# GpSimd takes X's low parts in a fixed list, VectorE sums the coefficients of the step polynomial

## The chip, the cores and the metric

One Trainium2 chip, all 8 cores, each a full copy of the program on its own rotation of the batches. The time is the device time of the slowest core in microseconds (us). Before the change the median of 3 runs was 187.93 us (187.89 to 188.22). Each core has five engines with their own instruction queues, which work in order and wait for each other through semaphores: TensorE (PE, with its weight loads PEld), VectorE (DVE), ScalarE (ACT), GpSimd (POOL) and SyncE (SP, which issues the transfers).

## The reference, cut to what matters

`x` is (16, 512, 128), `adj` (512, 512), all float32. Two layers, each followed by a layer norm of `x + layer(x)`:

```python
# layer 0: graph convolution with two batch norms over all 16 x 512 rows
A_norm = A + eye;  deg = A_norm.sum(0) + A_norm.sum(1) - diagonal(A_norm)
A_hat  = A_norm * dinv[:, None] * dinv[None, :]          # dinv = rsqrt(deg)
agg    = einsum('nm,bmd->bnd', A_hat, features)
h      = relu(batchnorm(agg @ W1.T + b1, g1, be1))       # 256 hidden
out    = batchnorm(h @ W2.T + b2, g2, be2)
# layer 1: 8 Euler steps
h = x @ fc_in_w.T + fc_in_b
for _ in range(8):
    f = alph * 0.5 * (adj @ h - h) + h @ w_eff - h + x0  # w_eff = w * clip(d) @ w.T
    h = h + f / 8
```

The batch norms need the statistics of all 16 batches, so each core computes layer 0 up to the second batch norm for all of them, and the rest for its own two.

## The kernel before, in words

Every float32 product that needs full accuracy is split: a high part (rounded to the matmul's format by ScalarE or VectorE) and a low part, the difference. A product is then three matmuls (line 945: high by high, and each high by the other's low). Low parts are subtractions of two tiles in on-chip memory (SBUF); they are what this change moves between engines.

The 8 Euler steps are one polynomial in two commuting matrices: P = adj with rows scaled by c (A_n scaled by c_n gives `Pn_32`, its transpose is A_T scaled by `c_row`), and R, the powers of dt times w_eff (`R_pow`, made in four groups, `r_power(0..3)` on TensorE, `r_powers` on VectorE, `r_low` on GpSimd line 326). The coefficient matrices `G_32` are stored from TensorE's products F by ScalarE (`f_store`, line 479), and then 36 terms are added, (m, k) with m + k < 8: a constant times R_pow[m] into slot k. GpSimd does it, scaling into a temporary `g_tmp` (line 363, 36 operations) and adding whole slices of slots (line 373, 15 operations). At the end come `G_hi` on ScalarE (line 506) and `G_lo` on GpSimd (line 385).

**The aggregation stage**, about 16 to 88 us, runs over batches b = 0 to 15 and is written out by hand on each engine, interleaved with the preparation of the matrices for layer 1:

- TensorE: `aggregate(b)` (12 matmuls: X's high and low part of batch b by A_hat's), then `hidden(b-1)` (6 matmuls by W1), so that b alternates between two buffers; r_power(2) after aggregate(1), r_power(3) after hidden(1), and from b = 4 to 9 an `f_mul` after the hidden product. The first f_mul waits for all four `r_low` (R_ready 4), r_power(3) for the first three.
- VectorE: `agg_scale(b)` (line 698, out of PSUM), statistics of a batch before (line 706), `agg_low(b)` (line 702), statistics, `x_low(b+2)` (line 667, X's low part, which aggregate(b+2) waits for); at b = 4 and 8 `add_diagonal` (line 717, 4 operations on 128x128), at b = 3 `row_factor`.
- ScalarE: `agg_high(b)` (463), `z_store` of batch b-1 twice (470), `x_high(b+2)` (442), then f_store, and at b = 5 and 9 the high parts of P (`p_high`, `pt_high`).
- GpSimd: X's low part of batch 0 (333), the diagonal of A_T (339), r_low(1), r_low(2), the scaling of Pn (347), r_low(3), `Pn_lo` (351) when it is there, the scaling of A_T by c_row (356), the 51 operations of the coefficient sums, `PT_lo` (382), G_lo (385), W2_32 (390). None of these depends on a batch, and all follow each other as they come.
- SyncE: X comes through a ring of four buffers, refilled when X_lo of the batch is made.

Behind it TensorE squares P (`p_square`, 18 matmuls of it before the next stage, waiting for `Pn_ready` and `PT_ready`), while VectorE (lines 751 to 765) and ScalarE make the batch norm's scale and shift. Then **the project stage**: per pair j of batches ScalarE's ReLU (528), high parts on VectorE (787) and ScalarE (532), low parts on VectorE (790) and GpSimd (395), two output products on TensorE; the last batch's h_lo is GpSimd's too (398). Lines 804 to 810 are the second batch norm's scale and shift. After that come layer 1 and the output.

Of the kernel before, what the change touches and what calls it, by code (L numbers as in the profile page):

```python
# [42 lines left out]
def gnn_core(nc, x, adj_t, adj, vectors, weights, out):  # L43
# [12 lines left out]
    with ExitStack() as ctx:  # L56
# [107 lines left out]
        b_lo = at("b_lo", 86, [P, P], F32R)  # L164
        g_tmp = at("g_tmp", 87.5, [P, STEPS, D])
        assert base + 207.5 * 1024 <= nc.sbuf_usable_end
# [14 lines left out]
        def sem(name):  # L181
# [11 lines left out]
        dve_link = sem("dve_link")  # L193
        pool_link = sem("pool_link")

# [12 lines left out]
            "wTd_ready", "R_mm", "R_hi_ready", "R_ready", "fb_hi_ready", "fb_ready"))  # L208
        F_mm, F_evac, G_sum_ready, G_hi_ready, G_ready = (sem(n) for n in (
            "F_mm", "F_evac", "G_sum_ready", "G_hi_ready", "G_ready"))  # L210
# [3 lines left out]
        X_hi_ready, X0_split, X_split, agg_done, ag32_ready, ag_hi_ready, agg_split = (sem(n) for n in (  # L214
            "X_hi_ready", "X0_split", "X_split", "agg_done", "ag32_ready", "ag_hi_ready", "agg_split"))
        z_done, z_stored, z_read, bn1_var, bn1_sd, bn1_ready = (sem(n) for n in (
# [98 lines left out]
        def _(pool):  # L315
# [14 lines left out]
            for t in range(T):  # L330
                if t == 2:

                    pool.tensor_tensor(X_lo[:, 0], x_tile(0), X_hi[:, 0].bitcast(F32), ALU.subtract).wait_op(
                        X_hi_ready, 1, GE).then_inc(X0_split, 1)
# [5 lines left out]
            r_low(1)  # L340
            r_low(2)


            pool.wait_ge(c_ready, 1)
            pool.wait_ge(adj_in, 16)
            for t in range(T):
                pool.tensor_scalar(Pn_32[:, t], A_n[:, t], c_n[:, t:t + 1], 1.0, ALU.mult, ALU.mult).then_inc(
                    P_scaled, 1)
            r_low(3)
            for t in range(T):  # L350
                pool.tensor_tensor(Pn_lo[:, t], Pn_32[:, t], Pn_hi[:, t].bitcast(F32),
                                   ALU.subtract).wait_op(Pn_hi_ready, t + 1, GE).then_inc(Pn_ready, 1)
            pool.wait_ge(Ah_ready, T)
            pool.wait_ge(c_row_ready, 1)
            for t in range(T):
                pool.tensor_tensor(A_T[:, t], A_T[:, t], c_row[:], ALU.mult).then_inc(P_scaled, 1)

            pool.wait_ge(F_evac, STEPS + 1)
            link = 0
            for m in range(STEPS):  # L360
                for k in range(STEPS - m):
                    coef = DT * comb(m + k, k) + (1.0 if k == 0 and m == 0 else 0.0)
                    scaled = pool.tensor_scalar(g_tmp[:, g_slot(k)], R_pow[:, m], coef, 1.0, ALU.mult, ALU.mult)  # L363
                    if m and k == 0:

                        scaled.wait_op(pool_link, link, GE)
                scaled.then_inc(pool_link, 1)
                link += 1

                for parity in range(min(2, STEPS - m)):  # L370
                    top = max(k for k in range(STEPS - m) if k % 2 == parity)
                    slots = slice(g_slot(top), g_slot(parity) + 1)
                    added = pool.tensor_tensor(G_32[:, slots], G_32[:, slots], g_tmp[:, slots],  # L373
                                               ALU.add).wait_op(pool_link, link, GE)
                added.then_inc(pool_link, 1)
                link += 1
            pool.wait_ge(pool_link, link)
            pool.sem_inc(G_sum_ready, 1)


            for t in range(T):
# [3 lines left out]
            pool.tensor_tensor(G_lo[:], G_32[:], G_hi[:].bitcast(F32), ALU.subtract).wait_op(  # L385
                G_hi_ready, 1, GE).then_inc(G_ready, 1)
# [46 lines left out]
        def _(act):  # L433
# [39 lines left out]
            def f_store(i):  # L473

                act.wait_ge(F_mm, i + 1)
                for m in range(3 * (i % 3), 3 * (i % 3) + 3):
# [27 lines left out]
            for b in range(B):  # L504
                if b == B - 1:
                    act.activation(G_hi[:], G_32[:], ACT.Copy).wait_op(G_sum_ready, 1, GE).then_inc(G_hi_ready, 1)
                if b < B - 1:
                    agg_high(b)
                if b >= 1:
                    for f in range(FH):  # L510
                        z_store(b - 1, f)
                if b + 2 < B:
                    x_high(b + 2)
                if F_FROM <= b < F_FROM + 6:
                    f_store(b - F_FROM)
                if b == PN_FROM:
                    p_high()
                if b == PT_FROM:
                    pt_high()

            z_store(B - 1, 0)
# [96 lines left out]
        def _(dve):  # L618
# [46 lines left out]

            def x_low(b):
                dve.tensor_tensor(X_lo[:, b % 2], x_tile(b), X_hi[:, b % 2].bitcast(F32), ALU.subtract).wait_op(
                    X_hi_ready, b + 1, GE).then_inc(X_split, 1)
# [3 lines left out]
            x_low(1)  # L672
            for t in range(T):
# [38 lines left out]

            def add_diagonal(tile, factor, before, ready):

                for t in range(T):
                    part = tile[:, t, t * P:(t + 1) * P]
                    dve.scalar_tensor_tensor(out=part, in0=ident[:], scalar=factor[:, t:t + 1], in1=part, op0=ALU.mult,
                                             op1=ALU.add).wait_op(P_scaled, before + t + 1, GE).then_inc(ready, 1)

# [4 lines left out]
            for b in range(B - 1):  # L724
# [13 lines left out]
                if b == 3:  # L738
                    row_factor()
                if b == PN_FROM - 1:  # L740
                    add_diagonal(Pn_32, c_d, 0, Pn_32_ready)
                if b == PT_FROM - 1:
                    add_diagonal(A_T, c_dn, T, PT_32_ready)
            z_stats(B - 3, 1)
# [192 lines left out]
        def _(pe):  # L937
# [39 lines left out]
            def aggregate(b):  # L977
# [6 lines left out]
                for t in range(T):  # L984
                    k = slice(t * D, (t + 1) * D)
                    hi, lo = ((Ah_hi_ready, t + 1), (Ah_ready, t + 1)) if b == 0 else (
                        (X_split, b) if t == 0 else None, None)
                    last = split_mm(bank[b % 2], X_hi[:, b % 2, k], X_lo[:, b % 2, k], Ah_hi[:, t], Ah_lo[:, t],
                                    t == 0, t == T - 1, hi=hi, lo=lo, late="m")
# [276 lines left out]
```

## Time and profile before

| what | us |
|---|---|
| median of 3 runs | 187.93 |
| profiled execution, span of the slowest core (core 3) | 184.3 |
| spans of the eight cores | 182.9 to 184.3 |
| TensorE busy | 163.9 |
| VectorE busy | 140.2 |
| ScalarE busy | 95.8 |
| GpSimd busy | 85.8 |

The span runs from the first to the last instruction of one profiled execution on the slowest core; the page gives no other time for it. Engines are named PE, PEld, DVE, ACT, POOL and SP in the rows, lines are those of the kernel. The line of busy tenths cuts the span into 40 slices of 4.6 us. A busy engine may still be waiting inside an instruction: a row's duration holds the wait for a port of the memory, while a wait for a semaphore shows as idle time before the row.

### The profile page before, as it was taken

To read this page: it belongs to the slowest core of one execution; us is meant where nothing else is said; L and a number is where in the kernel's file an instruction comes from. 1 tells how busy PE (TensorE), PEld (TensorE's weight loads), DVE (VectorE), ACT (ScalarE), POOL (GpSimd) and SP (SyncE) were. 2 spreads that over 40 slices of the span, in tenths; PEclk is the share of its full clock that TensorE was granted. 3 is DMA by queue.
4 is the path that set the end of the run, shared out by engine and by line. 5 is a ranking of instruction groups with operands and counts; after the bars stand their busy time and mean duration, and the time that the engine had idled before them with its cause. 6 is when DMAs were issued, how large, how long until landed. Compare 5 with 4: busy or idle time off the path is not lost.

```text
span 184.3 us, 2527 instructions; the slowest of 8 cores (182.9 to 184.3 us)
## 1 busy us (share of the span) xinstructions
PE 163.9 (89%) x831; PEld 134.0 (73%) x831; DVE 140.2 (76%) x278; ACT 95.8 (52%) x188; POOL 85.8 (47%) x120
## 2 busy tenths in 40 slices
PE   4659999999999999999079999899898999999990
PEld 3446868888888888886066766466667999999980
DVE  0189889998899979988977999997897822424674
ACT  2577335457755675550719999901666311111323
POOL 3042170200999999998970566337689100000001
PEclk9999999999999999999759999999999999999997
DMA  5798012212125000000000000000000000000003
GB/s 87 153 378 254 12 62 59 57 57 57 57 62 164 7 0 0 0 4 0 0 0 2 0 0 0 2 4 0 0 0 0 4 0 0 4 0 0 0 4 114
DMA packets 3900, 7.38 MB, mean 40 GB/s; under 512 B 432, under 2 KB 1072, under 8 KB 3760
## 3 DMA queue, kind: packets, MB, share of 16 engines
q1 hardware_dynamic: 3888, 7.22, 13.8%
q8 instruction: 7, 0.11, 0.3%
q14 instruction: 5, 0.04, 0.1%
HBM read 6.69 MB, written 0.52 MB: 39 GB/s over the span
## 4 chain that ended last, share of the span: by engine, by line
PE 56%; DVE 29%; ACT 6%; DMA 4%; issue 3%; SPq 0%; DVEq 0%; ACTq 0%
PE banks L945 50%; DMA A_T<-adj_t 4%; ACT zT L528 3%; DVE h_lo L790 3%; DVE st L768 3%; DVE h_hi L787 3%; PE banks L1089 2%; DVE x L840 1%; DVE small L760 1%; DVE Ah_lo L674 1%; DVE A_sum L651 1%; DVE ag_lo L702 1%; PE banks L1001 1%; DVE st_y L922 1%; ACT x_hi L572 1%
## 5 line engine op out<-in xcount | busy, mean ns | idle before, releaser
L945 PE MATMUL banks<-Ah_hi,X_hi 128*128 128x512 f32 x64 | 25.2, 393 | 0.0
L945 PE MATMUL banks<-Ah_lo,X_hi 128*128 128x512 f32 x64 | 25.0, 391 | 0.0
L945 PE MATMUL banks<-Ah_hi,X_lo 128*128 128x512 f32 x64 | 24.9, 389 | 0.0
L463 ACT ACTIVATE ag_hi<-ag 128x512 fp32r<-128x512 f32 x15 | 9.5, 635 | 25.6 <-DVE ag L698 25.6
L528 ACT ACTIVATE zT<-zT,small 128x1024 f32<-128x1024 f32 (+1 forms) x20 | 19.9, 1057 | 4.8 <-DVE small L762 4.8
L706 DVE BATCH_NORM_STATS2 st<-zT 128x6 f32<-128x512 f32 x28 | 19.0, 681 | 0.0
L594 ACT ACTIVATE V_hi<-V 128x256 fp32r<-128x256 f32 x16 | 6.4, 418 | 22.6 <-DVE V L891 22.6
L945 PE MATMUL banks<-V_hi,P_hi 128*128 128x256 f32 x64 | 18.1, 283 | 0.0
L945 PE MATMUL banks<-V_hi,P_lo 128*128 128x256 f32 x64 | 18.1, 283 | 0.0
L945 PE MATMUL banks<-V_lo,P_hi 128*128 128x256 f32 x64 | 18.1, 283 | 0.0
L429 POOL TENSOR_SCALAR y_out<-y_out,mv_y,rs_y 128x128 f32<-128x128 f32 x1 | 0.8, 787 | 37.2 <-DVE rs_y L924 37.2
L702 DVE TENSOR_TENSOR ag_lo<-ag,ag_hi 128x512 fp32r<-128x512 f32 x15 | 14.3, 953 | 4.1 <-ACT ag_hi L463 3.0
L470 ACT ACTIVATE zT<-banks 128x512 f32<-128x512 f32 x32 | 17.2, 591 | 0.0
L395 POOL TENSOR_TENSOR h_lo<-zT,h_hi 128x512 fp32r<-128x512 f32 x6 | 9.8, 1630 | 12.3 <-ACT h_hi L532 10.7
L891 DVE TENSOR_TENSOR V<-banks,ZB 128x256 f32<-128x256 f32 x12 | 4.9, 425 | 13.8 <-PE banks L945 13.8
L373 POOL TENSOR_TENSOR G<-G,g_tmp 128x384 f32<-128x384 f32 (+3 forms) x15 | 14.3, 975 | 0.7
L326 POOL TENSOR_TENSOR R_lo<-R_pow,R_hi 128x128 fp32r<-128x128 f32 (+2 forms) x4 | 3.4, 850 | 23.4 <-DVE R_hi L645 23.4
L945 PEld LDWEIGHTS banks<-Ah_lo,X_hi 128*128 128x128 f32 x64 | 12.0, 188 | 3.1 <-DVE Ah_lo L674 0.2
L363 POOL TENSOR_SCALAR g_tmp<-R_pow 128x128 f32<-128x128 f32 x36 | 13.5, 388 | 1.6
L945 PEld LDWEIGHTS banks<-Ah_hi,X_lo 128*128 128x128 f32 x64 | 12.0, 188 | 2.2
L945 PEld LDWEIGHTS banks<-Ah_hi,X_hi 128*128 128x128 f32 x64 | 12.0, 188 | 2.1
L945 PE MATMUL banks<-h_hi,W_hi 128*128 128x512 f32 x22 | 12.7, 575 | 0.0
(203 smaller groups left out, 484.2 us busy)
## 6 DMA issues: line engine op xcount, KB each, us to landing
X_ring<-x SPq DMA_DIRECT2D x14, 256.0 KB, 3.1
A_T<-adj_t SPq DMA_DIRECT2D x4, 256.0 KB, 7.2
A_n<-adj SPq DMA_DIRECT2D x1, 1024.0 KB, 10.5
X_own<-x SPq DMA_DIRECT2D x2, 256.0 KB, 3.9
out<-y_out SPq DMA_DIRECT2D x4, 128.0 KB, 1.8
raw<-weights SPq DMA_DIRECT2D x1, 320.0 KB, 8.7
vec<-vectors SPq DMA_DIRECT2D x1, 73.5 KB, 4.0
```

What stands on the lines that cost most here:

```text
L363: scaled = pool.tensor_scalar(g_tmp[:, g_slot(k)], R_pow[:, m], coef, 1.0, ALU.mult, ALU.mult)
L373: added = pool.tensor_tensor(G_32[:, slots], G_32[:, slots], g_tmp[:, slots], ALU.add).wait_op(pool_link, link, GE)
L395: pool.tensor_tensor(h_lo[j % SLOTS][:, 2], zT[:, 1, 2 * j + 1], h_hi[j % SLOTS][:, 2].bitcast(F32), ALU.subtract).wait_op(h_hi1, n + 1, G ...
L463: act.activation(ag_hi[:, b % 2], ag_32[:, b % 2], ACT.Copy).wait_op(ag32_ready, b + 1, GE).then_inc(ag_hi_ready, 1)
L470: act.activation(zT[:, f, b], z_bank(b, f), ACT.Copy).wait_op(z_done, FH * b + f + 1, GE).then_inc(z_stored, 1)
L528: act.activation(z, z, ACT.Relu, bias=t1[:, f:f + 1], scale=s1[:, f:f + 1]).then_inc(h_ready, 1)
L594: act.activation(V_hi[:, i % 2, t], V_32[:, t], ACT.Copy).wait_op(V_sum, T * i + t + 1, GE).then_inc(V_hi_ready, 1)
L702: dve.tensor_tensor(ag_lo[:, b % 2], ag_32[:, b % 2], ag_hi[:, b % 2].bitcast(F32), ALU.subtract).wait_op(ag_hi_ready, b + 1, GE).then_inc ...
L706: return dve.bn_stats(st1[:, f, b], zT[:, f, b]).wait_op(z_stored, FH * b + f + 1, GE)
L768: dve.bn_stats(st2[:, 2 * j + e], o_bank(j, e)).wait_op(o_done, 2 * j + e + 1, GE).then_inc(o_read, 1)
L787: dve.tensor_copy(hi, z).wait_op(h_ready, relu_count(j, 0, 2), GE).then_inc(h_hi0, 1)
L945: done = pe.matmul(dst, w, m, start=begin, stop=end, skip_group_check=shared)
```

## The change

It does the following:

- VectorE no longer makes X's low parts from batch 2 on. It takes that of batch 0 (from GpSimd) and keeps that of batch 1.
- GpSimd runs one list over b = 0 to 13: in each batch `x_low(b+2)` first, and behind it r_low(2) and the first piece of A_T's scaling (b = 1), two pieces (b = 2), the fourth and r_low(3) (b = 3), two of Pn_lo (b = 4, 5), two of PT_lo (b = 6, 7). From b = 8 to 13 it has only x_low.
- Pn's scaling goes to ScalarE (`pn_scale`, b = 1 and 2). `p_high` and `pt_high` come at b = 4 and 5 (5 and 9 before), `add_diagonal` at b = 3 and 4 (4 and 8 before).
- The coefficient sums go to VectorE: 36 operations (scale and add in one) at the end of its batches 7 to 14, five or four each. `G_hi` stands at the end of ScalarE's loop, and `G_lo` in GpSimd's queue behind the loop of the project stage.
- The semaphores follow, SyncE's waits for the ring too.

```diff
-        F_FROM, PN_FROM, PT_FROM = 4, 5, 9
+        F_FROM, PN_FROM, PT_FROM = 4, 4, 5
+        G_SHARES = {7: 5, 8: 5, 9: 5, 10: 5, 11: 4, 12: 4, 13: 4, 14: 4}
@@ SyncE
                 if b == RING:
                     sp.wait_ge(X0_split, 1)
+                elif b == RING + 1:
+                    sp.wait_ge(X1_split, 1)
                 elif b < FIRST_OWN:
-                    sp.wait_ge(X_split, b - RING)
+                    sp.wait_ge(X_split, b - RING - 1)
@@ GpSimd
-            (X_lo of batch 0, Pn's scaling, Pn_lo, A_T's scaling, the sums with g_tmp, PT_lo, G_lo, each in one go)
+            def x_low(b):
+                pool.tensor_tensor(X_lo[:, b % 2], x_tile(b), X_hi[:, b % 2].bitcast(F32), ALU.subtract).wait_op(
+                    X_hi_ready, b + 1, GE).then_inc(X_split, 1)
+            r_low(1)
+            for b in range(B - 2):
+                x_low(b + 2)
+                if b == 1:
+                    r_low(2)
+                    pool.wait_ge(Ah_ready, T)
+                    pool.wait_ge(c_row_ready, 1)
+                    pt_scale(0)
+                elif b == 2:
+                    pt_scale(1)
+                    pt_scale(2)
+                elif b == 3:
+                    pt_scale(3)
+                    r_low(3)
+                elif b in (PN_FROM, PN_FROM + 1):
+                    pn_low(2 * (b - PN_FROM))
+                    pn_low(2 * (b - PN_FROM) + 1)
+                elif b in (PT_FROM + 1, PT_FROM + 2):
+                    pt_low(2 * (b - PT_FROM - 1))
+                    pt_low(2 * (b - PT_FROM - 1) + 1)
...
             (behind the project stage's h_lo, ahead of the last batch's)
+            pool.tensor_tensor(G_lo[:], G_32[:], G_hi[:].bitcast(F32), ALU.subtract).wait_op(
+                G_hi_ready, 1, GE).then_inc(G_ready, 1)
@@ ScalarE, in its loop
+                if b in (1, 2):
+                    if b == 1:
+                        act.wait_ge(c_ready, 1)
+                        act.wait_ge(adj_in, 16)
+                    pn_scale(range(2 * b - 2, 2 * b))
@@ VectorE, ahead of the degree
+            dve.tensor_tensor(X_lo[:, 0], x_tile(0), X_hi[:, 0].bitcast(F32), ALU.subtract).wait_op(
+                X_hi_ready, 1, GE).then_inc(X0_split, 1)
@@ VectorE
+            terms = [(m, k) for m in range(STEPS) for k in range(STEPS - m)]
+            last_add = [None] * STEPS
+            def coefficient_sums(count):
+                for m, k in terms[:count]:
+                    coef = DT * comb(m + k, k) + (1.0 if k == 0 and m == 0 else 0.0)
+                    slot = G_32[:, g_slot(k)]
+                    added = dve.scalar_tensor_tensor(out=slot, in0=R_pow[:, m], scalar=coef, in1=slot, op0=ALU.mult,
+                                                     op1=ALU.add)
+                    if last_add[k] is not None:
+                        added.wait_op(dve_link, last_add[k], GE)
+                    last_add[k] = linked(added)
+                del terms[:count]
@@ VectorE, in its loop
-                if b + 2 < B:
-                    x_low(b + 2)
+                if b in G_SHARES:
+                    if b == min(G_SHARES):
+                        dve.wait_ge(F_evac, STEPS + 1)
+                    coefficient_sums(G_SHARES[b])
```

## Rows read from the trace of the kernel before

**Rows 1.** The page: TensorE's busy time, its busy tenths, and its granted clock
```profile
PE 163.9 (89%) x831; PEld 134.0 (73%) x831; DVE 140.2 (76%) x278; ACT 95.8 (52%) x188; POOL 85.8 (47%) x120
...
PE   4659999999999999999079999899898999999990
...
PEclk9999999999999999999759999999999999999997
```

**Rows 2.** The chain of waits in order: start us, duration us, what
```profile
27.79 58.29 PE banks L945 x259
...
88.53 0.95 DVE small L752 x2
...
89.50 0.95 DVE small L756
...
90.48 1.20 DVE small L757
...
92.99 2.48 DVE small L760
...
95.96 5.21 ACT zT L528 x6
...
128.01 0.17 DVE small L806
```

**Rows 3.** The waits, all of them: who waited for whom, us in total, times, longest
```profile
PE banks L945 <- POOL PT_lo L382: 5.3, 1, 5.3
```

**Rows 4.** The timeline, GpSimd: start us, duration us, engine, line, operation
```profile
13.06 1.26 POOL L333 TENSOR_TENSOR X_lo<-X_ring,X_hi 128x512 fp32r<-128x512 f32 x1
...
23.63 0.74 POOL L326 TENSOR_TENSOR R_lo<-R_pow,R_hi 128x256 fp32r<-128x256 f32 x1 [3.59 <-DVE R_hi L645]
...
33.69 1.29 POOL L326 TENSOR_TENSOR R_lo<-R_pow,R_hi 128x512 fp32r<-128x512 f32 x1 [6.50 <-DVE R_hi L645]
...
87.93 4.93 POOL L382 TENSOR_TENSOR PT_lo<-A_T,PT_hi 128x512 fp32r<-128x512 f32 x4 [0.23 <-POOL G L373]
92.82 2.64 POOL L385 TENSOR_TENSOR G_lo<-G,G_hi 128x1152 fp32r<-128x1152 f32 x1
```

**Rows 5.** The timeline, TensorE: wake-up, hidden(1), r_power(3), first f_mul, aggregate(5)
```profile
13.02 2.20 PE L975 MATMUL banks<-wake,ones 128*128 128x512 f32 x5
...
26.70 0.50 PE L945 MATMUL banks<-ag_hi,W_hi 128*128 128x512 f32 x1
...
28.82 0.39 PE L945 MATMUL banks<-R_hi 128*128 128x512 f32 x1
...
37.68 0.33 PE L945 MATMUL banks<-R_hi,f_hi 128*128 128x384 f32 x1
...
38.20 0.40 PE L945 MATMUL banks<-Ah_hi,X_hi 128*128 128x512 f32 x1
```

**Rows 6.** The timeline, VectorE
```profile
24.48 0.69 DVE L690 TENSOR_TENSOR b_lo<-b,b_hi 128x128 fp32r<-128x128 f32 x1
...
40.76 1.13 DVE L717 SCALAR_TENSOR_TENSOR Pn<-ident,small,Pn 128x128 f32<-128x128 f32 x4
...
51.84 1.67 DVE L702 TENSOR_TENSOR ag_lo<-ag,ag_hi 128x512 fp32r<-128x512 f32 x1
...
59.41 1.26 DVE L717 SCALAR_TENSOR_TENSOR A_T<-ident,small,A_T 128x128 f32<-128x128 f32 x4
...
76.60 0.69 DVE L698 TENSOR_TENSOR ag<-banks,dinv_row 128x512 f32<-128x512 f32 x1
```

**Rows 7.** The timeline, ScalarE: X's high parts of batches 3 and 15
```profile
27.50 0.63 ACT L442 ACTIVATE X_hi<-X_ring 128x512 fp32r<-128x512 f32 x1
...
78.82 0.63 ACT L442 ACTIVATE X_hi<-X_own 128x512 fp32r<-128x512 f32 x1
```

**Rows 8.** The timeline, end of the project stage
```profile
118.92 1.20 DVE L790 TENSOR_TENSOR h_lo<-zT,h_hi 128x1024 fp32r<-128x1024 f32 x1
...
122.67 1.28 POOL L398 TENSOR_TENSOR h_lo<-zT,h_hi 128x512 fp32r<-128x512 f32 x1 [4.83 <-DVE h_hi L797]
```

**Rows 9.** Windows: busy us of each engine, then TensorE's granted clock
```profile
90.00:91.00 1.00, 0.00 (x0) 0.00 (x0) 0.97 (x2) 1.00 (x3) 1.00 (x2) 0.50 0.00 0
```

More of the change, by code:

```diff
@@ L164, in gnn_core @@
         b_lo = at("b_lo", 86, [P, P], F32R)
-        g_tmp = at("g_tmp", 87.5, [P, STEPS, D])
         assert base + 207.5 * 1024 <= nc.sbuf_usable_end
@@ L330, in _ @@
             for t in range(T):
-                if t == 2:
-                    pool.tensor_tensor(X_lo[:, 0], x_tile(0), X_hi[:, 0].bitcast(F32), ALU.subtract).wait_op(
-                        X_hi_ready, 1, GE).then_inc(X0_split, 1)
                 diag = A_T[:, t, t * P:(t + 1) * P]
@@ L339, in _ @@
                 pool.tensor_tensor(diag, diag, ident[:], ALU.add).then_inc(eye_added, 1)
[L340 to L350, printed above, removed]
+            def x_low(b):
+                pool.tensor_tensor(X_lo[:, b % 2], x_tile(b), X_hi[:, b % 2].bitcast(F32), ALU.subtract).wait_op(
+                    X_hi_ready, b + 1, GE).then_inc(X_split, 1)
@@ L351, in _, with pt_scale, pn_low @@
+            def pt_scale(t):
+                pool.tensor_tensor(A_T[:, t], A_T[:, t], c_row[:], ALU.mult).then_inc(PT_scaled, 1)
+            def pn_low(t):
                 pool.tensor_tensor(Pn_lo[:, t], Pn_32[:, t], Pn_hi[:, t].bitcast(F32),
                                    ALU.subtract).wait_op(Pn_hi_ready, t + 1, GE).then_inc(Pn_ready, 1)
[L353 to L376, printed above, removed]
@@ L377, in _, with pt_low @@
-            pool.wait_ge(pool_link, link)
-            pool.sem_inc(G_sum_ready, 1)
-            for t in range(T):
+            def pt_low(t):
                 pool.tensor_tensor(PT_lo[:, t], A_T[:, t], PT_hi[:, t].bitcast(F32),
                                    ALU.subtract).wait_op(PT_hi_ready, t + 1, GE).then_inc(PT_ready, 1)
-            pool.tensor_tensor(G_lo[:], G_32[:], G_hi[:].bitcast(F32), ALU.subtract).wait_op(
-                G_hi_ready, 1, GE).then_inc(G_ready, 1)
+            r_low(1)
@@ L480, in f_store, with pn_scale @@
                                    scale=float(comb(STEPS, j))).then_inc(F_evac, 1)
+            def pn_scale(tiles):
+                for t in tiles:
+                    act.activation(Pn_32[:, t], A_n[:, t], ACT.Copy, scale=c_n[:, t:t + 1]).then_inc(Pn_scaled, 1)
             def p_high():
@@ L519, in _ @@
                     pt_high()
+                if b == B - 1:
+                    act.activation(G_hi[:], G_32[:], ACT.Copy).wait_op(G_summed, 1, GE).then_inc(G_hi_ready, 1)
             z_store(B - 1, 0)
@@ L664, in _ @@
             n = linked(dve.tensor_copy(dinv_hi, dinv).wait_op(dinv_ready, 1, GE))
-            def x_low(b):
-                dve.tensor_tensor(X_lo[:, b % 2], x_tile(b), X_hi[:, b % 2].bitcast(F32), ALU.subtract).wait_op(
-                    X_hi_ready, b + 1, GE).then_inc(X_split, 1)
             dve.tensor_tensor(dinv_lo, dinv, dinv_hi.bitcast(F32), ALU.subtract).wait_op(
                 dve_link, n, GE).then_inc(dinv_ready, 1)
-            x_low(1)
+            dve.tensor_tensor(X_lo[:, 1], x_tile(1), X_hi[:, 1].bitcast(F32), ALU.subtract).wait_op(
+                X_hi_ready, 2, GE).then_inc(X1_split, 1)
             for t in range(T):
@@ L711, in row_factor, with add_diagonal @@
                 dve.tensor_tensor(c1, c_rs, c_d, ALU.add).wait_op(dve_link, n, GE).then_inc(c1_ready, 1)
-            def add_diagonal(tile, factor, before, ready):
+            def add_diagonal(tile, factor, scaled, ready):
                 for t in range(T):
@@ L717, in add_diagonal @@
                     dve.scalar_tensor_tensor(out=part, in0=ident[:], scalar=factor[:, t:t + 1], in1=part, op0=ALU.mult,
-                                             op1=ALU.add).wait_op(P_scaled, before + t + 1, GE).then_inc(ready, 1)
+                                             op1=ALU.add).wait_op(scaled, t + 1, GE).then_inc(ready, 1)
+            terms = [(m, k) for m in range(STEPS) for k in range(STEPS - m)]
[10 more added lines that the diff above has]
+                del terms[:count]
             def z_stats_psum(b, f):
@@ L739, in _ @@
                     row_factor()
+                if b in G_SHARES:
+                    if b == min(G_SHARES):
+                        dve.wait_ge(F_evac, STEPS + 1)
+                    coefficient_sums(G_SHARES[b])
+                if b == max(G_SHARES):
+                    dve.wait_ge(dve_link, links[0])
+                    dve.sem_inc(G_summed, 1)
                 if b == PN_FROM - 1:
-                    add_diagonal(Pn_32, c_d, 0, Pn_32_ready)
+                    add_diagonal(Pn_32, c_d, Pn_scaled, Pn_32_ready)
                 if b == PT_FROM - 1:
-                    add_diagonal(A_T, c_dn, T, PT_32_ready)
+                    add_diagonal(A_T, c_dn, PT_scaled, PT_32_ready)
             z_stats(B - 3, 1)
```

16 lines of the change are left out of this document (7 added, 9 removed).

## The prediction

> **What bounds the kernel now.** I read the page first: TensorE is busy for 163.9 of 184.3 us, and its busy line has one hole, in the middle, where the clock line falls too [rows 1]. The chain of waits says what sits there. From 27.79 to 86 us it is TensorE alone, 259 matmuls with no gap, 0.2275 us each of 512 columns (the mean, 58.29 / 259, has shorter ones in it); then at 88.5 the end goes over to VectorE, and a row of tiny operations on batch-norm coefficients (128x2 and 128x1) runs until ScalarE's ReLU starts at 95.96 [rows 2]. One such operation takes 0.17 us where nobody disturbs it (L806); here L756 takes 0.95, L757 1.20 (L758 repeats it) and L760 2.48. Beside them GpSimd runs PT_lo, four subtractions in 4.93 us, 1.23 each, and then G_lo, 2.64 us [rows 4]. Each tiny operation waits for exactly one whole GpSimd operation. So GpSimd's late work costs the stage about 5 us, and TensorE stands 5.3 us for PT_lo, off the chain [rows 3].
>
> There are two regimes, then. Before 88 us TensorE is the bound, so any wait that the change gives it is lost for good. Behind 88 us a GpSimd that has nothing left to do is worth 5 us.
>
> Two rows give the rate of the sharing. GpSimd's 128x512 subtraction takes 1.26 us alone, VectorE's 0.69, of which 0.6 keep it from its next. VectorE's ag_lo at 51.84 took 1.67 us beside GpSimd's scaling of A_T, one wait of about 1.0 [rows 4, 6]. And three of three dependent operations (L756 to L758) each lost a turn: GpSimd's next queued operation starts before VectorE's next one. I take turns strictly: one VectorE operation with two inputs in on-chip memory, one whole GpSimd operation, and so on. The other reading, in which operations queued behind each other on VectorE pass in one go, is the first rival.
>
> The Trainium skill (SBUF — State Buffer, Who interferes with whom) says that a VectorE operation with two on-chip inputs and a GpSimd operation that reads the same memory exclude each other, that whoever issues first keeps the ports for its whole instruction, and that VectorE operations with one such input don't contend. That rule speaks against this change, which sets 36 two-input operations of VectorE into the batches in which GpSimd now subtracts. By the rule each costs a wait wherever GpSimd's next one has issued first; the trace agrees for L756 to L760.
>
> **The gain behind the stage.** PT_lo and G_lo are gone from 88 to 95.4. The small operations then cost: L752 0.95 as now, L756 to L760 about 0.17 each (ScalarE's root between them 0.3), the two of L762 0.4 or less: bn1 is ready 2.85 us after 87.83 instead of 8.0. Gain 5.15 us. What is late next: TensorE's 18 matmuls of P squared at 0.2275 us (4.1), which end 1.2 us after the ReLUs start; ScalarE is the busier one there, so this costs nothing. Bounds: 4.5 to 5.4.
>
> **The front.** X_lo of batch 0 moves to VectorE (0.68), in a pause of VectorE of 0.8 us ahead of L661, while L662 behind it loses its wait for GpSimd's X_lo. But TensorE's wake-up matmuls run until 15.2 anyway [rows 5], 0.3 before its next work begins now. So -0.3 to +0.2; I take 0.
>
> **R_lo of the third group of powers.** GpSimd's list puts r_low(2) behind x_low(3). Now r_low(2) is done at 24.37 [rows 4], and r_power(3), which waits for it, starts at 28.82 on TensorE after a stall at 26.70 to 27.79 for ag_lo(1) [rows 5]. After: VectorE loses x_low(2) (0.6) and two waits for the Pn scaling (b_lo L690 took 0.69 beside it, and 0.2 to 0.3 is what such a one takes alone; b_hi the same [rows 6]), less what new ones cost, so ag(1) and with it X_hi(3) come 0.9 earlier: X_hi(3) ends at 27.2 (28.13 now [rows 7]). Then x_low(3) 1.26 and r_low(2) 0.74: 29.25. TensorE, no longer stalled before it, is there at 27.9 and waits. Net +0.5 (0.3 to 1.0).
>
> **R_lo of the last powers.** r_low(3) now ends at 34.98 [rows 4]; the first f_mul, which waits for it, starts at 37.68 without a gap [rows 5]. After, it is the last of three in the list of b = 3: x_low(5), pt_scale(3), r_low(3). Aggregation 3 starts at 30.0 and is done at 32.95; then ag on VectorE, ag_hi, two zT copies and X_hi on ScalarE, which from the start of ag to the end of X_hi take 2.85 (76.60 to 79.45 [rows 6, 7]): X_hi(5) at 35.9. Three GpSimd operations of 1.27 [rows 4] and 0.1 for what VectorE puts between: 39.9. TensorE wants it at 37.68 + 0.5 = 38.2. Stall 1.8 (1.4 to 2.2). The two together: +2.3 us, and neither needs any turn-taking.
>
> **Batches 3 to 6.** Here GpSimd has three operations per batch: 3 x 1.26 and 0.45 for VectorE's ag_lo between them, 4.3 us against TensorE's 4.64 (12 + 6 matmuls of 0.2275 and f_mul 0.52 [rows 5]); that just fits. But row_factor (two dependent tiny operations) and the first add_diagonal fall beside x_low(5), pt_scale(3) and r_low(3): VectorE comes to ag(4) at 40.5 instead of 37.1. In the next batch the last of the four L717 (alone 0.27 each, 1.13 together [rows 6]) waits out x_low(6) and pn_low(0), to 46.3. Then ag(5), ag_hi, two zT, X_hi: 49.2, x_low(7) at 50.5; TensorE wants it at 49.7. Stall 0.85 (0 to 1.5).
>
> **Batch 7.** GpSimd is in pt_low(1), x_low(9), pt_low(2), pt_low(3) without a pause, and VectorE has five coefficient terms. Four of them wait one operation each, 58.3 to 62.4; ag(8) starts at 62.9, 4.7 us late. Through ag_hi, zT twice, X_hi and x_low(10) this reaches TensorE at 67.1, which would have been ready at 64.5. Stall 2.65 (0 to 3.5).
>
> **Batches 8 to 12.** One round now is: ag and ag_hi until zT and X_hi are done, 76.60 to 79.45, 2.85 us [rows 6, 7]; x_low(b+2) on GpSimd 1.3; behind it the terms that it held up, three of five, 3 x 0.2 to 0.26. Sum 4.75 to 4.95, with four terms 4.55 to 4.7. TensorE's batch without f_mul takes 4.09. As batch 7 used up the slack (about 1.0), each round's excess is a stall: three of 0.75 and two of 0.5: 3.2 us (0 to 4.5).
>
> **The tail.** G_lo now follows the sixth h_lo of pair 6 on GpSimd. Shifted as the rest, it starts where VectorE's h_hi leaves the ports, 0.6 ahead of L790 (118.92 now [rows 8]), and holds it up 2.0 us; L793 to L797 move with it, and h_lo0_last on GpSimd (122.67, 1.27) too. TensorE had 0.4 to 0.9 us in hand at each; the last o_done is 1.1 later (0 to 2.0). That is ahead of bn2, so it counts.
>
> **Free edits.** pn_scale on ScalarE: four of 0.53 in b = 1 and 2, where ScalarE is idle half the time (it delays ag_hi(2) by 0.4, inside the r_low(2) stall; 0.4 without that cover). p_high and pt_high in neighbouring batches: ScalarE's 4.75 against 4.64, covered. G_hi earlier: nothing waits. SP's waits for the ring of X move with X_lo, up to 1.3 us, against two batches of lead (8 us) for a 3 us transfer.
>
> **Sum.** -5.15 + 0 + 0.5 + 1.8 + 0.85 + 2.65 + 3.2 + 1.1 = +4.95 us. On the span of 184.3 this gives 189.3. The page gives no time of its own for the profiled execution beside that span; the median of the runs is 187.93, 3.6 above it. Predicted: 187.93 + 4.95 = 192.9 us, own range 189.0 to 195.5 (the 7.8 us of batches 3 to 12 and tail halved, or their upper ends, 11.5, less 1).
>
> **Rivals.** (A) The ports aren't handed over in turns when VectorE has a row of independent operations queued; it keeps them, and the rest fits in the slack. Then batches 3 to 12 cost 0 to 0.5 instead of 6.7, and the tail 1.1: -5.15 + 2.3 + 1.1 = -1.75, 186.2 us; without the tail 185.1. For it: the four L717 at 59.41 took 1.26 together beside GpSimd's g_tmp, and 1.13 alone at 40.76 [rows 6], though GpSimd's operations were short there too. Against: L756 to L758, and ag_lo's 1.67. It turns faster once batches 3 to 12 plus tail cost under 2.85 of the 7.8 that I give them. (B) The turns are real but only batch 7 and half of the later excess count, as x_low starts behind all five terms: -5.15 + 2.3 + 2 + 1.6 + 0.5 = +1.25, 189.2. (C) TensorE's new gaps (1.8 and 2.6 us) drop its clock. Now a pause that began at 87.8 had the granted clock at 0.50 in 90 to 91 [rows 9], and it held there for 3.5 us of matmuls at 0.43 instead of 0.2275. Two such falls cost 1.6 us each: 196.1. The Trainium skill (TensorE: Matmul & The Clock Gate, What's actually happening) says that an idle array goes to 1.2 GHz by default; the trace agrees for the 5.3 us pause. No row shows a pause of 2 us in this stage. (D) The list isn't kept, or X's low parts come on time anyway because ScalarE is earlier: this is the limit of A and has no chance of its own.
>
> **How the numbers follow.** Forecast 0.55, A 0.26, B 0.11, C 0.08. A is faster but for a sliver near zero; a measurement of this kernel tells 0.2% (0.4 us). B has a tail into "same". Faster 0.25, same 0.05, slower 0.70. The range takes C and most of A in: 185.8 to 196.3.
>
> **What the next profile would show.** Right: TensorE's gap at PT_lo gone, L756 to L760 at 0.2 each; f_mul(0) behind a wait of 1 to 2 us for R_lo L326; VectorE's coefficient operations with a mean of 0.6 us or more, against 0.26; TensorE's aggregation matmuls from batch 8 waiting for X_lo on GpSimd 0.5 to 0.8 us per batch; the stage ending at about 97 instead of 87.8. Wrong: coefficient operations at 0.3 us and a stage end near 90 (A), or L790 at 1.2 us beside G_lo (no tail). If f_mul(0) has no gap, my reading of GpSimd's order in time is wrong, and with it everything behind.

## The result: slower, 192.27 us, and the profile after

The changed kernel took 192.27 us (median of 4 runs, 191.55 to 193.52), where the kernel before took 188.07 (4 runs). The ratio is 1.022, with a 95% interval of 1.015 to 1.029: that it is slower is clear, but the interval reaches from under 2% to over it. Predicted was 192.9, with a range of 185.8 to 196.3. In most executions of before on a second chip, used for the experiments, some cores had a lower granted clock and the time was longer (median 191.4 us of 17), so times there are set beside the three in which no core was below 0.96 (187.92, 188.23 and 188.45 us, called 188.2 below). The profiled execution's span is 190.0 us on its slowest core (7) and was 184.3; the medians over the eight cores are 188.8 and 183.7, a difference of 5.1.

The page after, TensorE to GpSimd, the busy tenths and the clock line:

```profile
PE 167.1 (88%) x831; PEld 133.1 (70%) x831; DVE 145.0 (76%) x301; ACT 98.5 (52%) x192; POOL 72.4 (38%) x78
...
PE   4559997969999899999898999879798999999990
...
PEclk9999999999999999999999999999999999999998
...
DVE 44%; PE 30%; ACT 11%; issue 7%; DMA 4%; POOL 1%; SPq 1%; DVEq 0%; ACTq 0%; POOLq 0%
```

Against [rows 1] GpSimd gave up 13.4 us of its work and the hole in the middle of TensorE's line has gone, with the dip of its clock. What came instead are many small holes from slice 7 on. The last line is the share of the chain of waits. VectorE now holds 44% of it, TensorE 30%; in the page of before the same line is

```profile
PE 56%; DVE 29%; ACT 6%; DMA 4%; issue 3%; SPq 0%; DVEq 0%; ACTq 0%
```

The small operations behind the stage, in the chain of waits of the kernel after (start us, duration us, what):

```profile
98.75 0.17 DVE small L775
...
98.95 0.17 DVE small L776
...
99.14 0.16 DVE small L777
99.30 0.09 DVE small L778
...
99.42 0.16 DVE small L779
99.58 0.27 DVE small L781 x2
```

They are L756 to L762 of before, and take 0.16 us each where [rows 2] has 0.95, 1.20 and 2.48. The gain is there. The ReLU starts at 100.21 instead of 95.96, though, as the aggregation stage ends 8 to 9 us later.

**The time by stages.** Within one profiled execution the cores start their first aggregation at different times (14.4 to 16.8 us in this one), so I count from the start of aggregation 1 on each core. Up to the second batch norm the stages then agree between all eight cores within 0.3 us, and most within 0.1; the stretch behind it varies by 0.5 to 0.6 between the cores. The medians over the cores (read from the timelines: TensorE's first matmul of aggregation 1, ScalarE's first ReLU, VectorE's L804, which is L823 of after, and the end):

| stretch | before | after | difference |
|---|---|---|---|
| aggregation 1 starts | 18.8 | 18.7 | -0.1 |
| from there to the first ReLU | 76.66 | 80.21 | +3.55 |
| first ReLU to the second batch norm (L804) | 30.24 | 31.84 | +1.60 |
| from there to the end | 58.11 | 58.02 | -0.1 |

The first 3.55 are a loss of 8.45 up to the last product with W1 and a gain of 4.90 behind it. Where the 8.45 arise is seen in the lag of each aggregation's start on TensorE (core 7 of after against core 3 of before, both from aggregation 1):

| aggregation | 2 | 3 | 5 | 6 | 7 | 8 | 9 | 10 | 11 | 12 | 13 | 14 | 15 | last product by W1 |
|---|---|---|---|---|---|---|---|---|---|---|---|---|---|---|
| lag, us | 0.02 | 0.61 | 2.52 | 2.52 | 2.70 | 2.81 | 2.79 | 4.71 | 5.28 | 5.88 | 6.49 | 6.90 | 7.30 | 8.45 |

TensorE's two waits for R_lo, in its timeline after (start us, duration us; in brackets the idle time before and who ended it):

```profile
30.02 0.50 PE L964 MATMUL banks<-R_hi 128*128 128x512 f32 x1 [1.24 <-POOL R_lo L330]
...
40.81 0.41 PE L964 MATMUL banks<-R_hi,f_hi 128*128 128x384 f32 x1 [1.66 <-POOL R_lo L330]
...
66.81 0.50 PE L964 MATMUL banks<-Ah_hi,X_hi 128*128 128x512 f32 x1 [0.41 <-POOL X_lo L342]
```

The first two are the rows at 28.82 and 37.68 of [rows 5], which had no idle time before them. The third, aggregation 10, is the first of the waits for X_lo. Its delay is longer than the 0.41 us of idle time shown (the lag grows by 1.9 there), since the profile books the matmul before it to a modelled end.

VectorE's timeline after, where GpSimd is busy (Pn's diagonal; the terms of batch 7) and where it has only x_low (batches 8 and 9):

```profile
36.50 0.14 DVE L709 TENSOR_TENSOR small<-small 128x4 f32<-128x4 f32 x1
36.67 0.16 DVE L710 TENSOR_TENSOR small<-small 128x4 f32<-128x4 f32 x1
36.76 4.21 DVE L716 SCALAR_TENSOR_TENSOR Pn<-ident,small,Pn 128x128 f32<-128x128 f32 x4
40.89 0.68 DVE L697 TENSOR_TENSOR ag<-banks,dinv_row 128x512 f32<-128x512 f32 x1
...
57.75 4.88 DVE L727 SCALAR_TENSOR_TENSOR G<-R_pow,G 128x128 f32<-128x128 f32 x5
62.55 0.68 DVE L697 TENSOR_TENSOR ag<-banks,dinv_row 128x512 f32<-128x512 f32 x1
...
65.14 2.17 DVE L727 SCALAR_TENSOR_TENSOR G<-R_pow,G 128x128 f32<-128x128 f32 x5
67.23 0.68 DVE L697 TENSOR_TENSOR ag<-banks,dinv_row 128x512 f32<-128x512 f32 x1
```

Four operations on the diagonal took 4.21 us, where the same four took 1.13 in [rows 6]: each of three waited for a whole GpSimd operation. The five terms of batch 7 took 4.88, those of batch 8, beside one x_low, 2.17. From one ag to the next (62.55 to 67.23) the round is 4.68 us, longer than TensorE's batch of 4.09. GpSimd's side of it, in its timeline:

```profile
36.68 1.31 POOL L342 TENSOR_TENSOR X_lo<-X_ring,X_hi 128x512 fp32r<-128x512 f32 x1 [1.25 <-ACT X_hi L432]
37.95 1.34 POOL L346 TENSOR_TENSOR A_T<-A_T,c_row 128x512 f32<-128x512 f32 x1
39.24 1.31 POOL L330 TENSOR_TENSOR R_lo<-R_pow,R_hi 128x512 fp32r<-128x512 f32 x1
...
58.33 1.34 POOL L342 TENSOR_TENSOR X_lo<-X_ring,X_hi 128x512 fp32r<-128x512 f32 x1
59.63 2.65 POOL L353 TENSOR_TENSOR PT_lo<-A_T,PT_hi 128x512 fp32r<-128x512 f32 x2
```

Three of 1.3 us follow each other from 36.68 to 40.55, and VectorE's four from 36.76 to 40.97: one of each in turn. The same holds at 58.3 to 62.3. There the five terms took 0.78, 1.37, 1.38, 1.38 and 0.28 us: three waited for a whole GpSimd operation, and the first for the rest of one.

### The profile page after: what moved, and what is told of

Read it like the earlier page. It is cut to its first block, busy times and chain, and to the rows that moved or that the text cites. A ratio compares the mean times of both kernels' runs of the same rounds, so it can differ in the third digit from the quotient of the medians.

```text
span 190.0 us, 2512 instructions; the slowest of 8 cores (187.7 to 190.0 us)
## 1 busy us (share of the span) xinstructions
PE 167.1 (88%) x831; PEld 133.1 (70%) x831; DVE 145.0 (76%) x301; ACT 98.5 (52%) x192; POOL 72.4 (38%) x78
## 3 DMA queue, kind: packets, MB, share of 16 engines
q1 hardware_dynamic: 3888, 7.22, 13.4%
## 4 chain that ended last, share of the span: by engine, by line
DVE 44%; PE 30%; ACT 11%; issue 7%; DMA 4%; POOL 1%; SPq 1%; DVEq 0%; ACTq 0%; POOLq 0%
PE banks L964 23%; DVE G L727 9%; DVE ag_lo L701 4%; DVE ag L697 4%; DVE h_lo L809 4%; DVE st L705 4%; DMA A_T<-adj_t 4%; ACT ag_hi L453 4%; ACT zT L528 3%; DVE Pn L716 2%; DVE h_hi L806 2%; DVE st L787 2%; DVE A_T L716 2%; PE banks L1108 1%; DVE x L859 1%
## 5 line engine op out<-in xcount | busy, mean ns | idle before, releaser
L964 PE MATMUL banks<-Ah_hi,X_hi 128*128 128x512 f32 x64 | 26.2, 410 | 1.5 <-POOL X_lo L342 1.3
L342 POOL TENSOR_TENSOR X_lo<-X_ring,X_hi 128x512 fp32r<-128x512 f32 x12 | 15.7, 1311 | 27.6 <-ACT X_hi L432 27.6
L727 DVE SCALAR_TENSOR_TENSOR G<-R_pow,G 128x128 f32<-128x128 f32 x36 | 18.2, 567 | 0.0
L701 DVE TENSOR_TENSOR ag_lo<-ag,ag_hi 128x512 fp32r<-128x512 f32 x15 | 12.0, 801 | 5.3 <-ACT ag_hi L453 4.2
L697 DVE TENSOR_TENSOR ag<-banks,dinv_row 128x512 f32<-128x512 f32 x16 | 10.9, 678 | 2.8 <-ACT dinv_row L497 1.4
```

The lines of the kernel that those rows point to most:

```text
L342: pool.tensor_tensor(X_lo[:, b % 2], x_tile(b), X_hi[:, b % 2].bitcast(F32), ALU.subtract).wait_op(X_hi_ready, b + 1, GE).then_inc(X_split, 1)
L697: dve.tensor_tensor(ag_32[:, b % 2], bank[b % 2], dinv_row[:], ALU.mult).wait_op(agg_done, b + 1, GE).then_inc(ag32_ready, 1)
L701: dve.tensor_tensor(ag_lo[:, b % 2], ag_32[:, b % 2], ag_hi[:, b % 2].bitcast(F32), ALU.subtract).wait_op(ag_hi_ready, b + 1, GE).then_inc ...
L727: added = dve.scalar_tensor_tensor(out=slot, in0=R_pow[:, m], scalar=coef, in1=slot, op0=ALU.mult, op1=ALU.add)
L964: done = pe.matmul(dst, w, m, start=begin, stop=end, skip_group_check=shared)
```

## The experiments

All eight were run on another chip than the first timing; e5 and e6 are the two kernels there. The stages are compared by the traces, from aggregation 1 on, as above.

### The 36 coefficient operations left out

```diff
             def coefficient_sums(count):
-                for m, k in terms[:count]:
-                    ... (36 operations in all)
                 del terms[:count]
```

> The changed kernel with the 36 coefficient operations of VectorE left out (the stored F products go on as they are, so the polynomial's coefficients are incomplete); semaphores and everything else stay. Theory: each of the sums that falls beside a GpSimd subtraction waits for a whole one, which made batch 7 late by 2.6 us and each round from batch 8 to 12 longer than TensorE's 4.1 us. Then about 5.9 us go: 186 us, and the aggregation stage ends near 91 instead of 97. Rival: the 36 operations are covered (7 us of work in 33 us of stage) and the loss is that of GpSimd's fuller list in batches 1 to 7: then 190.5 to 192.

Measured: 186.56 us, and from aggregation 1 to the first ReLU 74.47 us instead of 80.21: 5.74 fewer, as the theory says (5.9). TensorE's lag is the same up to aggregation 9 (2.8 us on the median of the cores, as in the changed kernel), and from there on stays at 2.8 until the last product. So the loss of 8.45 parts cleanly: 2.8 arise up to batch 7, ahead of the sums, and 5.7 with them. Their own work is small (at 0.2 us apart 36 make 7 us, spread over a stage in which VectorE has room); the mean of one in the changed kernel was 0.57. The rival, covered sums, is out. This run takes away the work and the waits of the sums together; the run with X's low parts back on VectorE, below, tells the two apart.

### The low parts of the powers first

```diff
             for b in range(B - 2):
+                if b == 1:
+                    r_low(2)
                 x_low(b + 2)
                 if b == 1:
-                    r_low(2)
...
                 elif b == 2:
                     pt_scale(1)
-                    pt_scale(2)
+                    r_low(3)
                 elif b == 3:
+                    pt_scale(2)
                     pt_scale(3)
-                    r_low(3)
```

> The changed kernel with r_low(2) ahead of x_low(3) and r_low(3) at the end of GpSimd's batch 2 (one piece of A_T's scaling moves to batch 3 for it), so that TensorE's two waits for R_lo (1.6 and 2.0 us in the trace) go. Theory 1, the additive sum of the prediction: 2.3 us are won, 190 us. Theory 2: from batch 3 to the stage's end the round of VectorE, ScalarE and GpSimd is the bound, not TensorE, and it doesn't hang on the two waits; TensorE then only waits later, for ag_lo and X_lo. Then 0 to 0.7 us are won, 191.5 to 192.3.

Measured: 192.28 us, no gain. The trace shows why: aggregation 5 now starts 2.8 us earlier against aggregation 1 (18.62 instead of 21.43), so both waits are gone. But aggregation 6 waits 1.9 more and 7 another 0.9, and from aggregation 7 on the lags are those of the changed kernel (2.58, 2.68, 2.65, 4.58). At aggregation 15 it is 7.16 instead of 7.30 (core 3). VectorE's ag(4) and ag(5) are as late as ever (2.84 and 4.00 us behind those of before, 2.92 and 4.11 in the changed kernel). What TensorE waited for, in the list of all waits (us in total, times, longest): in the changed kernel

```profile
PE banks L964 <- POOL R_lo L330: 2.9, 2, 1.7
PE banks L964 <- POOL X_lo L342: 1.3, 4, 0.4
```

and in this run, which has no wait for R_lo,

```profile
PE banks L965 <- POOL X_lo L342: 2.6, 7, 0.5
PE banks L965 <- ACT ag_hi L454: 1.5, 2, 0.8
```

Theory 2 holds: TensorE's stall for R_lo had merely come before another that would have stood there anyway.

### G_lo in thirds, early in the project stage

```diff
+            def g_low(i):
+                g = slice(3 * i, 3 * i + 3)
+                pool.tensor_tensor(G_lo[:, g], G_32[:, g], G_hi[:, g].bitcast(F32), ALU.subtract).wait_op(
+                    G_hi_ready, 1, GE).then_inc(G_ready, 1)
             for n, j in enumerate(SPLIT_PAIRS):
...
+                if n < 3:
+                    g_low(n)
```

> The changed kernel with G_lo in three pieces of three slots (about 0.9 us each) behind GpSimd's h_lo of pairs 1, 2 and 3, where GpSimd stood idle 1.1 to 1.6 us, and not in one piece of 3.1 us behind pair 6. Theory: L809 (h_lo) took 3.04 us beside G_lo where 1.2 is its own; taking that away wins 1.1 to 1.6 us, 190.7 to 191.2. Rival: TensorE and the last o_done had that much in hand, or the pieces make VectorE wait as long in pairs 1 to 3: no change, 192.3.

In the changed kernel GpSimd and VectorE stand so at the end of pair 6 (timelines):

```profile
122.08 3.08 POOL L386 TENSOR_TENSOR G_lo<-G,G_hi 128x1152 fp32r<-128x1152 f32 x1
...
123.20 3.04 DVE L809 TENSOR_TENSOR h_lo<-zT,h_hi 128x1024 fp32r<-128x1024 f32 x1
```

h_lo is L790 of [rows 8], 1.20 us there. With G_lo in thirds, VectorE's timeline has

```profile
125.03 1.20 DVE L814 TENSOR_TENSOR h_lo<-zT,h_hi 128x1024 fp32r<-128x1024 f32 x1
```

and the stretch from the first ReLU to the second batch norm is 30.51 us on the median of the cores instead of 31.84: 1.33 of the 1.60 lost are back. Where the other 0.27 are lost was not followed; beside the pieces h_lo took 1.41 to 1.43 us three times, where 1.20 is its own. The time is 191.05 us, inside what was expected.

### GpSimd packed to the front, first try

```diff
-        F_FROM, PN_FROM, PT_FROM = 4, 5, 9
+        F_FROM, PN_FROM, PT_FROM = 4, 4, 9
@@ GpSimd: the scaling of A_T by c_row moves from behind Pn_lo to behind r_low(3)
             r_low(3)
+            for t in range(T):
+                pool.tensor_tensor(A_T[:, t], A_T[:, t], c_row[:], ALU.mult).then_inc(P_scaled, 1)
@@ ScalarE: G_hi at the end of b = 14; GpSimd: G_lo in three pieces behind PT_lo
@@ VectorE
-                if b == PN_FROM - 1:
+                if b == PN_FROM - 2:
                     add_diagonal(Pn_32, c_d, 0, Pn_32_ready)
```

> The kernel before, with GpSimd's work packed to the front and nothing given to other engines: A_T's scaling moves ahead of Pn_lo into GpSimd's idle time (35 to 41 us), Pn's diagonal comes at batch 2 and its high part at batch 4 so that Pn_lo starts at 41, G_hi comes at the end of ScalarE's batch 14 and G_lo in three pieces right behind PT_lo. GpSimd should be done by 88 us. Theory: the gain that the change was after (5.15 us on the coefficients of the first batch norm) comes without its losses: 182.9 us, L756 to L760 at 0.17 each. Rival: A_T's scaling beside VectorE's x_low and ag_lo stalls TensorE in batches 3 to 5 as it did in the changed kernel, or GpSimd isn't done by 88: 185 to 188.

Measured: 189.86 us, above the theory and above the rival's 188, and 78.66 us to the first ReLU: worse than the kernel before by 2.0 in the stage. From the last product by W1 on it needs 4.9 us instead of 10.0, so the gain behind the stage did come; 7 us were lost ahead of it. The reason is the mistake that I had just described. At b = 2 the diagonal fell beside r_low(3) and the scaling of A_T:

```profile
L719 DVE SCALAR_TENSOR_TENSOR Pn<-ident,small,Pn x4: 344/1360/1384, 36.2 to 39.1; 128x128 f32<-128x128 f32 x4
```

(shortest, median and longest in ns, first and last start in us). Three of four waited for a whole operation, the ag behind them came 4.1 us late, and aggregation 5 started 5.3 us late, on all eight cores. This run also shows a clock that falls in the middle of the stage. Windows of one us, busy us of the five engines, then TensorE's granted clock:

```profile
40.00:41.00 1.00, 0.00 (x0) 0.00 (x0) 1.00 (x3) 0.00 (x0) 1.00 (x2) 1.00 0.00 0
41.00:42.00 1.00, 0.23 (x1) 0.23 (x2) 0.90 (x3) 0.92 (x2) 1.00 (x2) 0.86 0.00 0
42.00:43.00 1.00, 0.99 (x2) 0.27 (x2) 1.00 (x1) 1.00 (x3) 0.81 (x1) 0.50 0.00 0
...
47.00:48.00 1.00, 1.00 (x4) 0.71 (x4) 0.81 (x2) 1.00 (x6) 0.00 (x0) 0.50 0.00 0
```

TensorE did nothing from 39.2 to 41.8, and the granted clock was at its lower level, 1.2 GHz, from 42 to 48. The other seven cores show the same behind pauses of 2.54 to 2.59 us.

### GpSimd packed to the front, with the diagonal in GpSimd's pause

```diff
 (as above, but)
-                if b == PN_FROM - 2:
+                if b == 1:
                     add_diagonal(Pn_32, c_d, 0, Pn_32_ready)
```

> The kernel before with GpSimd's work packed to the front as in the run before (A_T's scaling in its idle time from 35 us, Pn_lo at 41, PT_lo behind the sums, G_hi at the end of batch 14, G_lo in three pieces behind PT_lo), but Pn's diagonal at VectorE's batch 1, where GpSimd stands idle, and not at batch 2, where four of its operations waited 4.1 us. Theory: the stage costs TensorE nothing, and the 5.15 us of the small operations come: 71.5 to 72.5 us from aggregation 1 to the first ReLU (76.7 before, 80.2 changed), 183 to 184 us. Rival: two of VectorE's operations a batch beside A_T's scaling and Pn_lo in neighbouring batches stall TensorE by 2 us and more: 186.

Measured: 184.93 us (183.47 to 185.45, 6 runs), 0.982 of the 188.2 of before on this chip; it beats both kernels, and lies between the theory (183 to 184) and the rival (186). From aggregation 1 to the first ReLU it takes 73.76 us, 2.9 fewer than before and 6.5 fewer than the changed kernel; the rest is as before (30.25 and 57.9). GpSimd's late work and VectorE's small operations, in their timelines:

```profile
85.45 5.49 POOL L382 TENSOR_TENSOR PT_lo<-A_T,PT_hi 128x512 fp32r<-128x512 f32 x4 [0.23 <-POOL G L373]
90.91 2.94 POOL L387 TENSOR_TENSOR G_lo<-G,G_hi 128x384 fp32r<-128x384 f32 x3
93.82 0.29 POOL L392 TENSOR_SCALAR W<-raw 128x128 f32<-128x128 f32 x1
```

```profile
93.53 0.33 DVE L758 TENSOR_TENSOR small<-small,vec 128x2 f32<-128x2 f32 x1
93.90 0.22 DVE L759 TENSOR_TENSOR small<-vec,small 128x2 f32<-128x2 f32 x1
94.15 0.16 DVE L760 TENSOR_TENSOR small<-small,vec 128x2 f32<-128x2 f32 x1
```

GpSimd is done with G_lo 0.3 us after L758 starts: just in time. The 5 us of gain came, and 2.1 of them were lost in the stage, the rival's part. Aggregation 6 starts 1.5 us and 7 another 0.5 late; then nothing is lost. The place is row_factor at b = 3, two dependent tiny operations beside A_T's scaling (VectorE's timeline):

```profile
39.34 0.90 DVE L669 TENSOR_TENSOR X_lo<-X_ring,X_hi 128x512 fp32r<-128x512 f32 x1 [0.20 <-ACT X_hi L444]
40.16 1.25 DVE L712 TENSOR_TENSOR small<-small 128x4 f32<-128x4 f32 x1
41.44 1.22 DVE L713 TENSOR_TENSOR small<-small 128x4 f32<-128x4 f32 x1
```

They need 0.15 us each, and their result is used only some 80 us later, by GpSimd at 124.2. That this place costs the 2 us is read from the trace; moving the two operations was not tried.

### X's low parts of batches 10 to 15 back on VectorE

```diff
@@ GpSimd
             for b in range(B - 2):
-                x_low(b + 2)
+                if b < 8:
+                    x_low(b + 2)
@@ VectorE, behind its terms
+                if 8 <= b < B - 2:
+                    dve.tensor_tensor(X_lo[:, b % 2], x_tile(b + 2), X_hi[:, b % 2].bitcast(F32), ALU.subtract).wait_op(
+                        X_hi_ready, b + 3, GE).then_inc(Xv_split, 1)
```

> The changed kernel with X's low parts of batches 10 to 15 back on VectorE, behind its coefficient terms. GpSimd then has nothing in batches 8 to 13. Theory, the ports in turns: VectorE gets 0.6 us more work per batch and still is faster, a round of 4.3 us with five terms and 4.1 with four where 4.68 and 4.49 were measured: 2 us fewer, 190.3. Rival, VectorE's amount of work is the bound: its round grows by 0.6, 194 to 195; or nothing changes, 192.3.

Measured: 190.22 us, and 77.28 us to the first ReLU instead of 80.21, 2.9 fewer where 2 were expected. VectorE got six operations more and became faster. Its round at batch 9, in the timeline:

```profile
68.75 0.69 DVE L698 TENSOR_TENSOR ag<-banks,dinv_row 128x512 f32<-128x512 f32 x1
69.35 0.69 DVE L706 BATCH_NORM_STATS2 st<-zT 128x6 f32<-128x512 f32 x1
70.14 0.69 DVE L702 TENSOR_TENSOR ag_lo<-ag,ag_hi 128x512 fp32r<-128x512 f32 x1
70.75 0.69 DVE L706 BATCH_NORM_STATS2 st<-zT 128x6 f32<-128x512 f32 x1
71.35 1.08 DVE L728 SCALAR_TENSOR_TENSOR G<-R_pow,G 128x128 f32<-128x128 f32 x5
72.35 0.68 DVE L758 TENSOR_TENSOR X_lo<-X_ring,X_hi 128x512 fp32r<-128x512 f32 x1
72.95 0.68 DVE L698 TENSOR_TENSOR ag<-banks,dinv_row 128x512 f32<-128x512 f32 x1
```

The five terms take 1.08 us instead of 2.17, and the round with x_low in it 4.20 instead of 4.68. TensorE's lag grows by 0.35 from aggregation 10 to 15 and by 0.4 behind that, where it grew by 2.6 and 1.15. So in the changed kernel the amount of VectorE's work isn't the bound; the waits for GpSimd are. An estimate agrees: without the 1.1 us that the five terms waited, the round of 4.68 would be 3.6, under TensorE's 4.09. In this run VectorE works back to back, and its 4.20 us are 0.1 over TensorE's. One other thing changed with the edit: the low part itself takes 0.68 us on VectorE instead of 1.3 on GpSimd, on TensorE's path.

### Both kernels once more

> The kernel before, once more, for its spread on this chip. The cores start their first aggregation anywhere between 14.1 and 17.2 us in the traces so far, and on some cores that aggregation takes 4.9 us where 3.0 is usual. Theory: this start is what the times of one kernel spread by; from the start of aggregation 1 to the first ReLU each core needs 76.7 us as in the first trace, and 30.2 from there to the second batch norm. Rival: the stages themselves take another time on this chip.

> The changed kernel once more, beside the runs of before on the same chip. Both theories of the loss agree here: from the start of aggregation 1 to the first ReLU 80.2 us (before 76.7), from there to the second batch norm 31.85 (before 30.2), together 5.1 more; the time 1.5 to 2.7% above before. If the time of before goes up by a slow start and that of this doesn't, the start is partly covered by the round of VectorE.

The stages agree with those of the first chip to 0.05 us, and to 0.13 behind the second batch norm: before 76.67, 30.25 and 57.98 us, after 80.25, 31.83 and 58.05. Only the start of the cores moves: aggregation 1 starts at 17.0 to 21.9 us in e5 and at 17.6 to 21.1 in e6. The time of after was 191.94 us (6 runs), 1.020 of the 188.2 of before. With executions of before up to 190.6 us taken in, the ratio is 1.013 (1.003 to 1.023). Both rest on few, so for size I trust the stages, +5.15 us up to the second batch norm on both chips, more than either. That the executions' times spread by the cores' start is shown only for the profiled ones.

## Why the prediction was right, and which of its steps were off

The direction and the main mechanism, operations that take turns on the ports, held. The sum came near: +4.95 us predicted, +5.1 by the medians of the spans, +4.2 by the medians of the timing. One premise failed, that every wait of TensorE ahead of 88 us is lost for good, and several terms were off in size and cancelled. By its own steps:

- **Taking turns on the ports.** Right, and the crux. L716 and L727 show it in operations that don't depend on each other too, which the rows of before had only shown for dependent ones. Rival A (VectorE's row passes in one go) is out. So is B, 189.2 us: X_lo started at 65.46 amid the terms (65.14 to 67.31), and the rounds of batches 8 to 12 cost 2.6 us where B gave them 1.6.
- **The gain behind the stage**, 5.15: it was 4.90. The operations take what was said; ReLU starts 0.3 us later behind them than it did before (99.85 to 100.21 in the chain, put down to issue; 95.87 to 95.96 before); why is open.
- **The front**, 0: right (-0.1).
- **R_lo of the third group**, +0.5: 0.6. **R_lo of the last powers**, +1.8: 1.9. The sizes were right. But "any wait that the change gives it is lost for good" was wrong, and with it "neither needs any turn-taking" as a statement on the sum. The experiment took both waits away and won nothing (192.28 us), for VectorE's lateness (2.9 us at ag(4), 4.1 at ag(5)) made TensorE wait for the same 2.5 us a batch or two later. So the loss up to batch 7 (2.8 us, 3.15 in the sum) was mostly put down to the wrong step, and its size came near by luck.
- **Batches 3 to 6**, +0.85: 0.3 (aggregations 6 to 9). I had row_factor's second operation wait for a GpSimd one. In the trace both went through (36.50 and 36.67) just ahead of x_low(5) at 36.68.
- **Batch 7**, +2.65: 1.9 at aggregation 10. Four of five terms waited, as forecast (one of them for part of an operation), and took 4.88 us.
- **Batches 8 to 12**, five rounds, +3.2: 2.6 (0.57, 0.60, 0.61, 0.41, 0.40). The round was given as 4.75 to 4.95 us, measured 4.68.
- **Not foreseen:** 1.15 us at the last product by W1, which waits for ag(15) on VectorE, 8.9 us late by then; TensorE had stood idle 0.86 us there. I had followed X_lo to TensorE up to batch 15 and left out the other thing that it takes from VectorE. This miss, with the tail (0.5), the gain (0.25) and R_lo (0.2), makes up for the three oversized terms (0.55, 0.75 and 0.6). That the sum is closer than its parts is luck. The wait, in TensorE's timeline after:

```profile
95.06 1.98 PE L1020 MATMUL banks<-ag,raw 128*128 128x512 f32 x4 [0.86 <-DVE ag L697]
```

- **The tail**, +1.1: 1.60. G_lo took the ports at once behind GpSimd's last h_lo and held h_lo for 1.8 us; TensorE had less in hand than the 0.4 to 0.9 that I counted.
- **What a time can tell.** The prediction counted on 0.2% (0.4 us); the interval of the ratio was 0.7% to either side, and only the stages resolve 0.1 us.
- **Rival C, the clock.** TensorE stood 1.66 us for R_lo before 40.81, and the clock line of after has no dip. The 2.6 us of stillness in the fourth experiment did bring it down. The Trainium skill (TensorE: Matmul & The Clock Gate, What's actually happening) says that an idle array goes to the lower clock; the trace of the fourth experiment agrees, and that of the changed kernel, with its 1.66 us, shows no fall.
- **One on-chip input or two.** In the traces statistics with one on-chip input took 0.68 us throughout, and the terms, with two, 0.28 alone and up to 1.38 beside a GpSimd operation. The rule of the Trainium skill (SBUF — State Buffer, Who interferes with whom) agrees. That no operation with one such input contends, as the prediction has it, is too broad: the cast b_hi, with one on-chip input, took 0.67 us at 23.78 in before, beside GpSimd's R_lo, and 0.23 in after with GpSimd idle. The Trainium skill, in the same section, excepts the modes in which VectorE uses both its ports.

## What to carry to other kernels

Count how often VectorE's two-input operations meet a busy GpSimd, not how long they are: a term of 0.2 us cost 1.3 wherever GpSimd had a queue, and giving VectorE more work (six operations of 0.6) beside an idle GpSimd made its round shorter. Taking away a stall of the bounding engine wins something only if nothing else is late right behind it; follow the lag past it before adding it up. And when one engine works late, look first for its own idle time earlier on: packing GpSimd's list to the front, with no work handed over, took 184.93 us, fewer than either kernel. The place of each piece decides, though: with the diagonal one batch later, beside GpSimd's queue, the same packing took 189.86.

## What the runs showed of the hardware

- Where both had operations queued, GpSimd and VectorE alternated one by one, also with VectorE operations that are independent and all ready: 3 of 4 in L716 (1.35 to 1.38 us each, 0.28 alone) and 3 of 5 in L727 waited for one whole GpSimd operation each, a fourth of L727 for the rest of one (0.78).
- An operation with one on-chip input can wait too: the cast b_hi took 0.67 us beside GpSimd and 0.23 without it.
- The stages up to the second batch norm repeat within 0.1 us between two chips (76.66 and 76.67 us before), while the start of aggregation 1 differs by up to 5 us between the cores of one execution (17.0 to 21.9 in e5). In the profiled executions most of the difference between the cores comes from before that point.
- The granted clock stayed at its upper level through a pause of TensorE of 1.6 to 1.7 us on all cores of the changed kernel, and went to the lower one after a pause of 2.6 on all cores of the fourth experiment.
